# Output and key/value projections as fp32 matmuls on unsplit operands, in an eight-core Mamba and attention kernel

### Which function is being tuned?

```python
x = L0_attn_u                                   # (1, 2048, 256), fp32
xn = _layernorm(x)
y = y * jax.lax.rsqrt(jnp.mean(y * y, axis=-1, keepdims=True) + EPS) * norm_w
x = x + y @ W_out.T + mixed                     # W_out.T: 512 x 256
xn = _layernorm(x)
k, v = xn @ Wk, xn @ Wv                         # together 256 x 128
q, logits = xn @ Wq, xn @ w_router
```

### Which lines change?

The split weights of the output and key/value projections become plain fp32 tiles that the DMA fills directly, and the two projections become plain fp32 matmuls. The transposed y is copied from PSUM once by ScalarE into a tile of two buffers; VectorE's `y_low` is gone. The transposed normed rows are copied once by ScalarE, which also gives back the ring's bank; ScalarE keeps an fp32 copy of the own tokens' columns besides, and VectorE subtracts their low part once for each half of the tokens (`own_low`) in place of once a chunk (`second_low`). The scans, the other fp32r products and the second phase stay as they are.

```diff
-BY_DVE = ("tr", "tr2", "mix", "dt", "kd", "qd")
+BY_DVE = ("tr", "mix", "dt", "kd", "qd")
...
-        wo_hi, wo_lo = (sb(f"wo_{n}", [P, KI, D], F32R) for n in ("hi", "lo"))
-        pw_hi, pw_lo = (sb(f"pw_{n}", [P, KD, KV], F32R) for n in ("hi", "lo"))
+        wo, pw = sb("wo", [P, KI, D]), sb("pw", [P, KD, KV])
...
-        yT_hi, yT_lo = sb("yT_hi", [P, KI, P], F32R), sb("yT_lo", [P, KI, P], F32R)
+        yT, xo_raw = sb("yT", [P, 2, KI, P]), sb("xo_raw", [P, KD, OWN])
...
             def second_high(c):
                 slot = ("tr2", c, 0)
                 act.wait_ge(ring_mm, SLOT[slot] + 1)
+                nc.scalar.activation(own_of(xo_raw, c), own_cols(slot), ACT.Copy)
                 nc.scalar.activation(own_of(s.xo_hi, c), own_cols(slot), ACT.Copy)
-                nc.scalar.activation(xn2T_hi[:], bank_of(slot)[:, 0:KD * P], ACT.Copy).then_inc(xn2_hi, 1)
+                nc.scalar.activation(xn2T[:], bank_of(slot)[:, 0:KD * P], ACT.Copy).then_inc(ring_act, 1)
...
-            def y_high(c):
+            def y_out(c):
                 act.wait_ge(ytr_mm, c + 1)
-                wait(act, out_mm, c)
-                nc.scalar.activation(yT_hi[:].rearrange("p k l -> p (k l)"), psum[:, B_YO, :], ACT.Copy).then_inc(y_hi, 1)
+                wait(act, out_mm, c - 1)
+                nc.scalar.activation(yT[:, c % 2].rearrange("p k l -> p (k l)"), psum[:, B_YO, :], ACT.Copy).then_inc(yT_ready, 1)
...
-                if c == 0:
-                    act.wait_ge(pw_in, 16)
-                    nc.scalar.activation(pw_hi[:], pw_raw, ACT.Copy).then_inc(w_hi_ready, 1)
-                    act.wait_ge(wo_scaled, 1)
-                    nc.scalar.activation(wo_hi[:], wo_raw, ACT.Copy).then_inc(w_hi_ready, 1)
...
-            def y_low(c):
-                dve.wait_ge(y_hi, c + 1)
-                wait(dve, out_mm, c)
-                nc.vector.tensor_tensor(yT_lo[:].rearrange("p k l -> p (k l)"), psum[:, B_YO, :],
-                                        yT_hi[:].rearrange("p k l -> p (k l)").bitcast(F32), ALU.subtract).then_inc(y_lo, 1)
...
-            def second_low(c):
-                dve.wait_ge(xn2_hi, c + 1)
-                nc.vector.tensor_tensor(own_of(s.xo_lo, c), own_cols(("tr2", c, 0)), own_of(s.xo_hi, c).bitcast(F32), ALU.subtract)
-                nc.vector.tensor_tensor(xn2T_lo[:], bank_of(("tr2", c, 0))[:, 0:KD * P], xn2T_hi[:].bitcast(F32), ALU.subtract).then_inc(ring_dve, 1)
+            def own_low(half):
+
+                dve.wait_ge(ring_act, taken_by_act("tr2", (half + 1) * NT // OT - 1, 0))
+                here = slice(half * P, (half + 1) * P)
+                nc.vector.tensor_tensor(s.xo_lo[:, :, here], xo_raw[:, :, here], s.xo_hi[:, :, here].bitcast(F32), ALU.subtract).then_inc(own_lo, 1)
...
                 if c == 0:
-                    dve.wait_ge(w_hi_ready, 4)
-                    nc.vector.tensor_tensor(wo_lo[:], wo_raw, wo_hi[:].bitcast(F32), ALU.subtract).then_inc(out_lo_ready, 1)
-                    nc.vector.tensor_tensor(pw_lo[:], pw_raw, pw_hi[:].bitcast(F32), ALU.subtract).then_inc(out_lo_ready, 1)
...
                     for k in range(KD):
                         here = slice(k * P, (k + 1) * P)
-                        i = mm3(nc, bank[:, 0:KV], xn2T_hi[:, here], xn2T_lo[:, here], pw_hi[:, k, :], pw_lo[:, k, :], k == 0, k == KD - 1)
+                        i = nc.tensor.matmul(bank[:, 0:KV], xn2T[:, k * P:(k + 1) * P], pw[:, k, :], start=k == 0, stop=k == KD - 1)
...
                 wait(pe, state_ready, c)
-                wait(pe, y_lo, c - 1)
+                wait(pe, yT_ready, c - 1)
...
             def projected(c):
-                pe.wait_ge(out_lo_ready, 3)
-                pe.wait_ge(y_lo, c + 1)
+                pe.wait_ge(wo_scaled, 1)
+                pe.wait_ge(yT_ready, c + 1)
                 pe.wait_ge(cb_ready, min(c + 3, NC))
                 for k in range(KI):
-                    i = mm3(nc, psum[:, B_CB, 0:D], yT_hi[:, k, :], yT_lo[:, k, :], wo_hi[:, k, :], wo_lo[:, k, :], k == 0, k == KI - 1)
+                    i = nc.tensor.matmul(psum[:, B_CB, 0:D], yT[:, c % 2, k, :], wo[:, k, :], start=k == 0, stop=k == KI - 1)
```

More of the change, by code:

```diff
@@ L300, in mixer_phase @@
         zdt_raw = zs[:, 1].rearrange("p c n -> p (c n)")[:, 0:KD * ZDT].rearrange("p (k n) -> p k n", k=KD)
-        wo_raw = s.k_parts[:].rearrange("p t g n d -> p (t g n d)")[:, 0:KI * D].rearrange("p (k n) -> p k n", k=KI).bitcast(F32)
         wq_raw = s.k_parts[:].rearrange("p t g n d -> p (t g n d)")[:, KI * D:KI * D + KD * OWNP].rearrange("p (k n) -> p k n", k=KD).bitcast(F32)
@@ L325, in mixer_phase @@
         xn = s.xn
-        xn2, xn2T_hi, xn2T_lo = sb("xn2", [P, D]), sb("xn2T_hi", [P, KD * P], F32R), sb("xn2T_lo", [P, KD * P], F32R)
+        xn2, xn2T = sb("xn2", [P, D]), sb("xn2T", [P, KD * P])
         def half_of(parts, q):
@@ L357, in mixer_phase @@
         ss, yvar, yr = sb("ss", [P, NC]), sb("yvar", [P, NC]), sb("yr", [P, NC])
-        yT_hi, yT_lo = sb("yT_hi", [P, KI, P], F32R), sb("yT_lo", [P, KI, P], F32R)
+        yT, xo_raw = sb("yT", [P, 2, KI, P]), sb("xo_raw", [P, KD, OWN])
         state, state_d = sb("state", [P, DI]), sb("state_d", [NS, DI])
         rope_parts = s.rope_parts
-        pw_raw = rot[:].rearrange("p c h d -> p (c h d)").rearrange("p (k n) -> p k n", k=KD)
         bias_raw = rope_parts[0:1].rearrange("p a n -> p (a n)")[:, 0:D]
@@ L373, in mixer_phase @@
             "masks_set", "zeroed", "a_exp", "a_ready", "wo_scaled", "fac_mm"))
-        w_hi_ready, zdt_lo_ready, xbc_lo_ready, out_lo_ready = sem("w_hi_ready"), sem("zdt_lo_ready"), sem("xbc_lo_ready"), sem("out_lo_ready")
+        w_hi_ready, zdt_lo_ready, xbc_lo_ready, mix_lo_ready, own_lo = (
+            sem(n) for n in ("w_hi_ready", "zdt_lo_ready", "xbc_lo_ready", "mix_lo_ready", "own_lo"))
         mix_hi_ready, bias_set = sem("mix_hi_ready"), sem("bias_set")
@@ L381, in mixer_phase @@
             "ring_mm", "seg_mm", "xtr_mm", "cb_mm", "ydiag_mm", "yoff_mm", "state_mm", "ytr_mm", "out_mm"))
-        xn_hi, ring_act, xc_ready, dt_exp, l_ready, xd_ready, ss_ready, y_hi, xn2_hi, v_out, rope_hi = (sem(n) for n in (
-            "xn_hi", "ring_act", "xc_ready", "dt_exp", "l_ready", "xd_ready", "ss_ready", "y_hi", "xn2_hi_ready", "v_out", "rope_hi"))
+        xn_hi, ring_act, xc_ready, dt_exp, l_ready, xd_ready, ss_ready, yT_ready, v_out, rope_hi = (sem(n) for n in (
+            "xn_hi", "ring_act", "xc_ready", "dt_exp", "l_ready", "xd_ready", "ss_ready", "yT_ready", "v_out", "rope_hi"))
         ring_dve, xn_ready, conv_step, conv_done, halo_done, dt_step, dt_abs, dA_ready, cb_ready, xdt_ready, m_ready, yoff_in, own_in, y_step, \
-            state_ready, y_lo, x_done, ln_step, xn2_ready = (sem(n) for n in (
+            state_ready, x_done, ln_step, xn2_ready = (sem(n) for n in (
                 "ring_dve", "xn_ready", "conv_step", "conv_done", "halo_done", "dt_step", "dt_abs", "dA_ready", "cb_ready", "xdt_ready", "m_ready",
-                "yoff_in", "own_in", "y_step", "state_ready", "y_lo", "x_done", "ln_step", "xn2_ready"))
+                "yoff_in", "own_in", "y_step", "state_ready", "x_done", "ln_step", "xn2_ready"))
         seg_ready, xw_ready, state_dec, zs_ready, y_ready, pow_step, yr_ready, rstd2_ready, rope_step, rope_done = (sem(n) for n in (
@@ L430, in _ @@
                 sp.dma_start(x[:, b * CH:(b + 1) * CH, :], xv[:, b * CH:(b + 1) * CH, :]).then_inc(x_in[b], 16)
-            sp.dma_start(wo_raw, a["w_out"]).then_inc(wo_in, 16)
-            sp.dma_start(pw_raw, a["w_proj"]).then_inc(pw_in, 16)
+            sp.dma_start(wo[:], a["w_out"]).then_inc(wo_in, 16)
+            sp.dma_start(pw[:], a["w_proj"]).then_inc(pw_in, 16)
             sp.dma_start(s.pick[:], a["pick"]).then_inc(pick_in, 16)
@@ L652, in taken @@
                 for slot in these:
-                    if slot[0] not in BY_DVE:
+                    if slot[0] not in BY_DVE and slot[0] != "tr2":
                         take(slot)
@@ L743, in _ @@
                 if 0 <= c - 1 < NC:
-                    y_high(c - 1)
+                    y_out(c - 1)
                 if c == 0:
@@ L1039, in _ @@
             nc.vector.scalar_tensor_tensor(mix_lo[:, :, 0:D], psum[:, B_YO, :].rearrange("p (k n) -> p k n", k=KD), float(RANK) ** -0.5,
-                                           mix_hi[:, :, 0:D].bitcast(F32), ALU.mult, ALU.subtract).then_inc(out_lo_ready, 1)
+                                           mix_hi[:, :, 0:D].bitcast(F32), ALU.mult, ALU.subtract).then_inc(mix_lo_ready, 1)
             dve.wait_ge(rstd_first, 4)
@@ L1050, in _ @@
             dve.wait_ge(wo_in, 16)
-            nc.vector.tensor_tensor(wo_raw, wo_raw, norm_w[:].unsqueeze(2).broadcast_to([P, KI, D]), ALU.mult).then_inc(wo_scaled, 1)
+            nc.vector.tensor_tensor(wo[:], wo[:], norm_w[:].unsqueeze(2).broadcast_to([P, KI, D]), ALU.mult).then_inc(wo_scaled, 1)
             z_silu(0, 2)
@@ L1060, in _ @@
                     next_state(c)
```

(21 more changed lines are left out.)

### What does the profiler show before the change?

One profiled execution on the slowest core, in us unless ns is written; L12 is line 12 of the kernel. 1 busy time (PEld: TensorE's weight loads), 2 busy tenths in 40 slices (PEclk: granted clock), 3 DMA queues, 4 the chain that ended last, 5 costly groups with the idle time before them and its releaser, 6 DMA issues. The chain is left out here.

```text
span 492.4 us, 9094 instructions; the slowest of 8 cores (487.0 to 492.4 us)
## 1 busy us (share of the span) xinstructions
PE 443.0 (90%) x3184; PEld 321.6 (65%) x3184; DVE 339.1 (69%) x721; ACT 249.3 (51%) x588; POOL 216.2 (44%) x253
## 2 busy tenths in 40 slices
PE   5898869699899789996968989989999999999996
PEld 2756656476677566774756667765677767676774
DVE  2795868987788867889567754456766665757533
ACT  2247535359356573651755433215545555656653
POOL 5230513664347625563467756123413444445430
PEclk9799979979999989998979988989999999999999
DMA  8900000000000000000000000031202222322100
GB/s 220 296 24 13 2 0 1 1 1 1 0 2 2 0 1 0 3 0 1 0 2 1 2 0 1 0 116 36 65 2 65 65 73 60 97 65 65 34 3 21
DMA packets 7790, 16.54 MB, mean 34 GB/s; under 512 B 1217, under 2 KB 4162, under 8 KB 7618
## 3 DMA queue, kind: packets, MB, share of 16 engines
q1 hardware_dynamic: 7600, 15.93, 10.7%
q10 hardware_dynamic: 146, 0.03, 0.1%
HBM read 15.70 MB, written 0.26 MB: 32 GB/s over the span
## 5 line engine op out<-in xcount | busy, mean ns | idle before, releaser
L1917 DVE TENSOR_REDUCE part_max<-psum 128x1 f32<-128x512 f32 (+1 forms) x80 | 49.2, 633 | 30.1 <-PE psum L1645 23.0
L1807 ACT ACTIVATE probs<-psum 128x512 f32<-128x512 f32 (+1 forms) x80 | 44.3, 554 | 47.5 <-PE psum L1670 27.4
L515 POOL TENSOR_TENSOR yv<-yv,scan 128x512 f32<-128x512 f32 x16 | 20.4, 1276 | 108.8 <-DVE scan L946 108.8
L1580 POOL TENSOR_TENSOR ex_lo<-ex_raw,ex_hi 128x768 fp32r<-128x768 f32 x22 | 41.1, 1868 | 46.9 <-ACT ex_hi L1779 46.9
L846 DVE SCALAR_TENSOR_TENSOR conv<-pre,small,conv 128x512 f32<-128x512 f32 x60 | 49.2, 877 | 0.2
L691 ACT ACTIVATE yT_hi<-psum 128x512 fp32r<-128x512 f32 x16 | 9.5, 595 | 60.2 <-PE psum L1289 60.2
L102 PE MATMUL psum<-stage 128*128 128x512 f32 (+1 forms) x80 | 36.0, 451 | 3.5 <-DVE stage L822 3.1
L1279 PEld LDWEIGHTS psum<-scan 128*128 128x128 f32 x256 | 33.4, 204 | 8.2 <-issue 8.2
L1684 PE MATMUL psum<-probs,values 128*32 128x128 f32 (+3 forms) x768 | 35.0, 256 | 0.0
L505 POOL TENSOR_TENSOR scan<-scan,decay 128x512 f32<-128x512 f32 x16 | 23.5, 1469 | 22.9 <-DVE scan L927 22.9
L1597 POOL TENSOR_TENSOR h_lo<-gated,h_hi 128x256 fp32r<-128x256 f32 x22 | 16.2, 736 | 38.2 <-ACT h_hi L1855 38.2
(11 more groups left out here) (297 smaller groups left out, 1349.3 us busy)
## 6 DMA issues: line engine op xcount, KB each, us to landing
ex_raw<-in_experts SPq DMA_DIRECT2D x22, 384.0 KB, 3.2
scan<-in_factors SPq DMA_DIRECT2D x1, 2048.0 KB, 16.1
x<-in_u SPq DMA_DIRECT2D x3, 512.0 KB, 18.6
xc<-in_w_xbc SPq DMA_DIRECT2D x1, 640.0 KB, 8.7
zs<-in_w_zdt SPq DMA_DIRECT2D x1, 520.0 KB, 7.3
x<-in_u SPq DMA_DIRECT2D x2, 256.0 KB, 3.8
k_parts<-in_w_out SPq DMA_DIRECT2D x1, 512.0 KB, 19.5
k_parts<-in_w_own SPq DMA_DIRECT2D x1, 274.0 KB, 5.9
```

The lines of the kernel that those rows point to most:

```text
L515: nc.gpsimd.tensor_tensor(yv[:, c % 2, :], yv[:, c % 2, :], xd[c % 2], ALU.add).then_inc(y_step, 1)
L1580: nc.gpsimd.tensor_tensor(w_lo[:, e % WRING, :], w_raw[:, e % RAWS, :], w_hi[:, e % WRING, :].bitcast(F32), ALU.subtract).then_inc(w_lo_re ...
L1807: nc.scalar.activation(probs[:, n % PRING, 0:w], psum[:, B_S + n % 2, 0:w], ACT.Exp, scale=float(DH) ** -0.5).then_inc(prob_ready, 1)
L1917: nc.vector.tensor_reduce(part_max[:, p % 2, sp % SPH, first // BANK:first // BANK + 1], psum[:, MAX_BANKS[u], 0:w], AX, ALU.max).then_inc ...
```

### How long did it take before?

| | before |
|---|---|
| median time, us | 493.93 |
| profiled execution: its own time / span of its slowest core, us | 494.07 / 492.4 |
| spans of the 8 cores, us | 487.0 to 492.4 |
| TensorE (PE) busy, us | 443.0 (90%) |
| VectorE (DVE) busy, us | 339.1 (69%) |
| ScalarE (ACT) busy, us | 249.3 (51%) |
| GpSimd (POOL) busy, us | 216.2 (44%) |
| stretch 86 to 300 us: TensorE busy / VectorE busy, us | 186.3 / 165.4 of 214 |
| `kv` of one chunk on TensorE, start of its first matmul to start of what follows, us | 0.72 (135.59 to 136.31) |
| granted TensorE clock of the core, share of full | 0.952 |

### Faster or slower?

The edit saved 2.6% of the run time.

| | before | after |
|---|---|---|
| median time, us | 493.84 | 479.34 |
| ratio to before, 95% interval | | 0.9735 [0.9705, 0.9765] |
| profiled execution: time / span of its slowest core, us | 494.07 / 492.4 | 481.53 / 479.8 |
| spans of the 8 cores, us | 487.0 to 492.4 | 471.4 to 479.8 |
| median of the 8 spans, us | 489.7 | 472.6 |

The change is faster by 2.65%, 13.1 us by the ratio (the two medians stand 14.5 us apart; comparisons here go by the ratio). The slowest core is core 4 before and core 1 after. Chunk steps are counted from 0 here, as in the kernel.

The account below looks back on a forecast made before the run. VectorE's queue was taken to set the start of each mixer step, TensorE's own work the rest. From 493.9 us, minus 15 us of recovered TensorE waiting, plus 3 us of added TensorE work, it forecast 482 us, range 475 to 490.

Parts of the forecast that it names:

- VectorE's relief: Mixer stage, every chunk: VectorE loses low parts of y and normed rows plus a ScalarE wait, some 27 us; 15 recovered.
- Besides the weights' split once: One-time splitting of the projection weights: named as further work VectorE loses, beyond some 27 us, with no size given.
- TensorE's added work: Projections in fp32: output adds 0.45 us a chunk, key/value saves 0.25; net +0.2 a chunk, about +3 us over 16.
- The way to the other side: Mixer steps: idle time shifts to ScalarE or GpSimd waits, fp32 projections cost 0.4 us more a chunk; about 503 us.

### Why was the prediction right in the sum and wrong in its parts?

The prediction said 482 us; the change takes 479.34 us. Its terms missed by more than that and cancelled; that the sum came out so close is in part luck.

- **The main cause.** The gain is the splitting work and its waits, and most of it falls at two places, not evenly over the chunks. With all of the splitting put back and only the fp32 matmuls kept, 11.7 of the 13.1 us were lost again. On a core near the median, step 0 and steps 10 and 11 hold 11.7 of the 17.4 us gained, the nine steps between them 3.2. In chunk step 0 VectorE waited for ScalarE's copies of the two weights, subtracted their low parts, and only then freed the banks for which TensorE stood 4.19 us. At the end of step 10 VectorE waited 6.21 us for a copy that ScalarE had queued behind a table load and six Silu activations, and TensorE stood 3.89 us for it. Reordering the kernel before at these two places alone, with all of its work kept, took it to 0.9839 of its time; the change took it to 0.9735. That is 7.9 (5.5 to 10.3) of 13.1 us, and 6.8 of 16.8 us on the median core: the order alone is worth about half, the rest came only with the work gone.
- **The clock multiplied both.** Behind these waits the granted clock was 0.83 and 0.66 in stretches of 10 us, and full after the change. With only the step-10 copy moved, TensorE idled 1.8 us less there, the matmuls behind took 4.55 us in place of 7.50 us, and the kernel took 4.6 us less. With only the weights' split put back in the changed kernel, a wait of 4.2 us and a clock of 0.67 behind it came back, and 7.8 us were lost. The prediction had no term for the clock.
- **VectorE's relief, 1.7 us a chunk, 15 us recovered: the step that failed.** The prediction had TensorE idle once per chunk for VectorE, 18.3 us in all, and took 15 us of it as recovered. There were eight such waits in those 15 steps. From 60 us on they fell from 19.1 to 12.9 us, so 6.2 us came back, 3.89 of them the one wait behind step 10, while the two longest, 4.7 and 4.5 us, hardly changed. The low part of y, most of the relief, was worth little: putting it back alone lost 0.8 us (3.6 us on the median core). It stood ahead of a VectorE copy for which the data comes from TensorE, and with it gone VectorE waits there, 18.7 us in place of the 8.7 us with it put back. The low part of the normed rows stood last in the step, straight ahead of the instruction TensorE waits for, and putting its handling back lost 7.2 us; moving the one copy of step 10 had given 4.6 us in the kernel before, so by that measure the smaller part is left for the work of all other chunks.
- **"Besides the weights' split once", priced at nothing.** Putting back this one-time split of the two weights alone lost 7.8 us, as much as anything else in the change. The row that shows it, TensorE idle 4.19 us ahead of the mix matmuls, was in the trace of before.
- **TensorE's added work, +3 us.** The output projection grew by 0.30 us a chunk, not by 0.45, and the key/value projection shrank by 0.25 us as forecast: +0.8 us in 16 chunks. With all of the splitting put back, so that the matmuls' form was the main thing changed, the kernel was even 0.27% below the kernel before (0.08 to 0.45%). The Trainium skill (FP8 and Floating Point Precision, "TensorE Precision Notes") counts four passes for true fp32, so 16 passes in place of 12 matmuls for the output projection. The trace has 1.73 us against 1.43 us, a factor of 1.21: by that count a pass at 256 columns took 0.108 us, and an fp32r matmul took 0.119 us. The prediction had scaled a 512-column matmul by columns to 1.88 us, 9% too much, and the excess of its forecast is there.
- **The way to the other side**, relief that only turns into other idle time, did happen for most of the low part of y. It did not for the rest, and the fp32 projections cost less than by columns, not more.

What stays open: the three parts, put back singly, lose 15.8 us, and 11.7 us together; the remaining 5 us between the two reorderings and the change (10 us on the median core) were not split further. No run held the waits and changed the clock, so its share is read from the timelines, not isolated.

### What carries over to other kernels?

Where an off-path engine sets the start of each step, ask where in its queue the removed work stands: ahead of a wait for the slow engine it is worth little (here 0.8 us of the metric, 3.6 us of the median core, for 1.3 us a chunk), while straight ahead of the instruction that the slow engine needs it can be worth more, which no run here isolates. List the longest single waits of both engines before adding up what recurs in every step, and follow each to its end; a one-time setup on the path, or one copy queued behind a table load, can weigh as much as sixteen chunks of relief, and its fix may be to reorder two lines. Price a gap of TensorE with the granted clock of the stretch behind it.

### What did the runs show of the hardware?

A lower clock does not follow every gap. After the change, cores 1 and 4 wait alike, 2.69 us each, in the last chunk's step, but behind it core 1 ran at 0.59 and core 4 at full clock (first core 1, then core 4):

```profile
278.42 0.45 PE L1190 MATMUL psum<-ident,xn 128*128 128x128 f32 x1 [2.69 <-issue]
```

```profile
280.00:290.00 10.00, 10.00 (x36) 7.01 (x35) 3.43 (x6) 2.38 (x5) 4.13 (x4) 0.59 0.01 2
```

```profile
275.38 0.30 PE L1190 MATMUL psum<-ident,xn 128*128 128x128 f32 x1 [2.69 <-issue]
```

```profile
276.00:286.00 10.00, 10.00 (x55) 7.94 (x55) 5.84 (x10) 3.60 (x10) 5.54 (x9) 1.00 0.01 2
```

From the end of this wait to the first matmul of the second phase core 1 took 37.0 us (278.42 to 315.41) and core 4 32.4 us (275.38 to 307.76). Core 1 had also begun step 0 later, by 3.1 us (L936 at 56.31 against 53.17). In each execution of the changed kernel the slowest core stood 5 us or more above the median one (477.3 to 479.8 us, against 471.5 to 472.6); what held back the slowest core of the other executions stays open. The metric is the slowest of eight cores, so it kept 13.1 us where the median core won 16.8 us.

The table load ahead of the Silu took 1.28 us, and the activation behind it began 1.30 us after the load did. The Trainium skill (ScalarE: Activation LUTs, "What ACT_TABLE_LOAD costs") gives about 1283 ns for the load, as here, and a drain of about 1380 ns besides; of that drain nothing shows in this place, where ScalarE was busy until 0.02 us before the load.
